# Self-attention and cross-attention rewritten together: values projected token-major, loops unrolled, probabilities and context values split in halves

**Trace summary.** How to read it: one execution, slowest core, us unless ns; L and a number is a source line. 1 busy time by engine, 2 the same in 40 slices (tenths; PEclk the granted TensorE clock), 3 DMA queues, 4 the chain that set the end, 5 groups by cost and what they waited for, 6 DMA issues and landing times. The chain is left out here.

```text
span 2537.6 us, 37651 instructions
## 1 busy us (share of the span) xinstructions
PE 2307.2 (91%) x13236; PEld 1409.0 (56%) x13236; DVE 1546.3 (61%) x1761; ACT 1150.5 (45%) x1195; POOL 1721.4 (68%) x776
## 2 busy tenths in 40 slices
PE   6579999999999999999999999999497999797999
PEld 5434444444444444444444444444296777597888
DVE  4266666666666667666666666666185777577222
ACT  4224444444444445444444444444243555444454
POOL 7227777777887788888888788878443888634111
PEclk9979999999999999999999999999798999998999
DMA  4311211112111111111211211121353344352000
GB/s 130 104 54 45 70 53 61 59 52 66 63 50 46 64 58 61 46 57 59 67 46 54 62 67 46 54 63 38 121 202 128 129 151 155 127 213 75 17 25 25
DMA packets 119699, 194.33 MB, mean 77 GB/s; under 512 B 36497, under 2 KB 87441, under 8 KB 115537
## 3 DMA queue, kind: packets, MB, share of 16 engines
q1 hardware_dynamic: 119632, 193.46, 22.8%
HBM read 95.37 MB, written 46.66 MB: 56 GB/s over the span
## 5 line engine op out<-in xcount | busy, mean ns | idle before, releaser
L1037 POOL TENSOR_TENSOR sums<-sums,probs 128x1024 f32<-128x1024 f32 x384 | 996.9, 2596 | 282.8 <-ACT probs L854 263.8
L940 DVE TENSOR_REDUCE maxima<-tops 128x2 f32<-128x1024 f32 x512 | 625.5, 1222 | 298.0 <-PE tops L792 297.9
L854 ACT ACTIVATE probs<-scores 128x2048 f32<-128x2048 f32 x256 | 480.8, 1878 | 422.6 <-PE scores L812 369.1
L824 PE MATMUL o_ps<-probs,v_tokens 128*64 128x512 f32 x2048 | 494.2, 604 | 0.0
L792 PE MATMUL tops<-k_hi,q_hi 64*128 64x512 f32 x1024 | 259.7, 504 | 67.4 <-DVE maxima L940 65.4
L824 PEld LDWEIGHTS o_ps<-probs,v_tokens 128*64 128x64 f32 x2048 | 130.2, 136 | 226.0 <-issue 207.4
L792 PEld LDWEIGHTS tops<-k_hi,q_hi 64*128 64x128 f32 x1024 | 96.9, 186 | 238.5 <-issue 125.1
L1032 POOL TENSOR_TENSOR sums<-probs 128x1024 f32<-128x1024 f32 x64 | 180.8, 2825 | 42.6 <-ACT probs L854 42.6
L807 PE MATMUL scores<-q_hi,k_lo 64*128 64x512 f32 x1024 | 204.9, 396 | 0.0
L807 PE MATMUL scores<-q_hi,k_hi 64*128 64x512 f32 x1024 | 204.2, 395 | 0.6 <-ACT probs L854 0.2
L807 PE MATMUL scores<-q_lo,k_hi 64*128 64x512 f32 x1024 | 204.3, 395 | 0.0
(11 more groups left out here) (176 smaller groups left out, 4542.9 us busy)
## 6 DMA issues: line engine op xcount, KB each, us to landing
q_rotated<-q_rows SPq DMA_DIRECT2D x64, 256.0 KB, 2.3
k_rotated<-k_rows SPq DMA_DIRECT2D x64, 256.0 KB, 4.0
divisor<-inv_d SPq DMA_DIRECT2D x64, 256.0 KB, 3.8
o_self<-o_raw SPq DMA_DIRECT2D x32, 512.0 KB, 4.2
po_o_raw<-o_self SPq DMA_DIRECT2D x16, 1024.0 KB, 4.8
ca_q_swapped<-ca_q_rows SPq DMA_DIRECT2D x64, 256.0 KB, 2.4
o_cross<-ca_o_sb SPq DMA_DIRECT2D x32, 512.0 KB, 3.1
pc_o_raw<-o_cross SPq DMA_DIRECT2D x16, 1024.0 KB, 4.8
```

The costliest lines, as they stand in the source:

```text
L824: mm = nc.tensor.matmul(o_ps[head[h]], v[u][:, 2 * kp + j, head[h]], probs[s % 2][:, j, h], start=(s % 4 == 0 and j == 0), stop=(s % 4 == ...
L854: nc.scalar.activation(probs[s % 2][:], scores[:], ACT.Exp, scale=SCALE).then_inc(s_exp.sem, 1)
L940: nc.vector.tensor_reduce(maxima[:, qt // 4, j, :, qt % 4:qt % 4 + 1], tops[:], AX.X, ALU.max) \
L1037: nc.gpsimd.tensor_tensor(sums[hf][:], sums[hf][:], probs[s % 2][:, j], ALU.add) \
```

**Timings so far.**

| | before |
|---|---|
| median of 3 runs | 2545.75 us (2539.41 to 2545.94) |
| the profiled execution's own time | 2539.36 us |
| its span | 2537.6 us |
| busy in the span | PE 2307.2 (91%), DVE 1546.3 (61%), ACT 1150.5 (45%), POOL 1721.4 (68%) |
| exponentials of self-attention (one in each of 256 steps) | 63 in 700 to 1100 us, 62 in 1100 to 1500 us |
| busy in 2000 to 2100 us (cross-attention) | PE 94.69, DVE 70.06, ACT 53.29, POOL 90.24 |
| exponentials of cross-attention (one per pair) | 27 in 2000 to 2200 us |
| product with the values in cross-attention, 2000 to 2200 us | 108 matmul records (four per pair), 50.8 us busy |

**Task.**

```python
B, N, D = 4, 1024, 256            # x; the context is (4, 64, 192)
H, DH = 16, 64
def _attn(xq, ctx, wq, wkv, wo, bo):
    q = _heads(xq @ wq)
    k, v = jnp.split(ctx @ wkv, 2, axis=-1)
    k, v = _heads(k), _heads(v)
    q, k = _rope(q, sq, cq), _rope(k, sk, ck)
    sim = jnp.einsum('bhnd,bhmd->bhnm', q, k) * DH ** (-0.5)
    a = jax.nn.softmax(sim, axis=-1)
    o = jnp.einsum('bhnm,bhmd->bhnd', a, v)
    return o.transpose(0, 2, 1, 3).reshape(...) @ wo + bo

attn_in = _adaln(x, cond, ln1...)
x = _attn(attn_in, attn_in, sa_wq, sa_wkv, sa_wo, sa_bo) + x      # self-attention
cross_in = _adaln(x, cond, ln1...)
x = _attn(cross_in, _ln(context, ...), ca_wq, ca_wkv, ca_wo, ca_bo) + x
ffn_in = _adaln(x, cond, ln2...)
x = gelu(ffn_in @ ff_w1 + ff_b1) @ ff_w2 + ff_b2 + x
```

**Modification.** Self-attention. The weights of queries and keys (`wqk`) and of the values (`wv`) become separate tiles. The values of two pairs are projected together and token-major: the activations are the stationary operand, 256 columns of `wv` move, and the transpositions go away. The negated maxima are added by four matmuls of 64 rows rather than of 32. One of the two small reductions of `combine` goes. DVE reads both maxima of a step first and does its other work behind them; `low(0)` and `low(1)` (the rounding halves of queries and keys) and `rope_add(0)` move to other steps. The rotated rows `z` get a wait for their swap. The hardware loop is written out.

Cross-attention. The turned probabilities are split in halves (ACT the high one, DVE the low one, as the last operation of its step), the start phase makes the values of the context in halves, and the product with them becomes three fp32r matmuls per half instead of one float32 matmul. The tiles for keys and values of the context are eight instead of four, loaded three pairs ahead instead of one.

```diff
+RING = 2 * B
@@ phase_start, vector engine: the low halves of the context's values @@
+                def v_low(r):
+                    after(dve, s_vhi, r, 4)
+                    for par, h in v_places:
+                        nc.vector.tensor_tensor(v_target(r, par, h, 1), v_source(r, par, h),
+                                                as_f32(v_target(r, par, h, 0)), ALU.subtract).then_inc(s_vlo.sem, 1)
@@ phase_self_attention @@
-        jobs = (("vturn", 0, 1), ("turn", 1, 0), ("vturn", 1, 1), ("sum", 1, -1), ("proj", 0, 2), ("proj", 1, 2),
-                ("proj", 2, 2), ("proj", 3, 2), ("proj", 4, 2), ("turn", 0, 1), ("proj", 5, 2), ("sum", 0, 0))
-        early = {1: 1, 2: 3, 3: 5, 6: 9, 7: 11}
-        late = {0: 0, 1: 2, 2: 4, 3: 6, 4: 7, 5: 8, 6: 10}
+        jobs = (("proj", 0, 2), ("turn", 1, 0), ("sum", 1, -1), ("proj", 1, 2), ("proj", 2, 2), ("proj", 3, 2),
+                ("turn", 0, 1), ("v", 0, 2), ("sum", 0, 0), ("v", 1, 2))
+        early = {2: 2, 7: 8}
+        late = {0: 0, 1: 1, 2: 3, 3: 4, 4: 5, 5: 6, 6: 7, 7: 9}
...
-        def run(eng, body):
-
-            for t in range(-2, HP - 2):
-                body(t, t % 2)
-            with eng.Fori(HP // 2 - 1, PAIRS // 2 - 1) as it:
-                for u in range(2):
-                    body(2 * it + u, u)
-            for t in range(PAIRS - 2, PAIRS + 1):
+        def run(body):
+
+            for t in range(-2, PAIRS + 1):
                 body(t, t % 2)
@@ tensor engine @@
+                def values(i, p):
+                    g = p // 2
...
+                    for c in range(2):
+                        first = (p // HP) * N + (4 * (p % 2) + 2 * i + c) * P
+                        steps = [(x, w, k) for k in range(KD)
+                                 for x, w in split_products(keep.xt_hi, keep.xt_lo, wv_hi, wv_lo)]
+                        for m, (x, w, k) in enumerate(steps):
+                            mm = nc.tensor.matmul(work[:, 2 * c * P:2 * (c + 1) * P], x[:, k, first:first + P], w[:, k],
+                                                  start=(m == 0), stop=(m == len(steps) - 1))
+                    mm.then_inc(s_vproj.sem, 1)
...
-                    elif kind == "vturn":
-                        if i == 0:
-                            after(pe, s_zread, p, 6)
-                        for c in range(4):
-                            mm = nc.tensor.transpose(work[:, c * P:(c + 1) * P],
-                                                     vt[:, (4 * i + c) * P:(4 * i + c + 1) * P], keep.ident[:])
-                        mm.then_inc(s_vturn.sem, 1)
...
-                            rows = slice(32 * (2 * h + j), 32 * (2 * h + j) + 32)
-                            mm = nc.tensor.matmul(scores[:, j, h], fold[rows], neg[hf][rows], start=False, stop=True)
+                            mm = nc.tensor.matmul(scores[:, j, h], fold[head[h]], neg[hf][head[h]], start=False, stop=True)
@@ scalar engine @@
                 def rows(i, p):
                     after(act, s_proj, p, i + 1)
-                    dst = (z + [vt])[i // 2][:, half(i % 2)]
-                    nc.scalar.activation(dst, work[:], ACT.Copy).then_inc(s_zread.sem, 1)
+                    if i % 2 == 0 and real(p - 1):
+                        act.wait_ge(s_swap[i // 2].sem, s_swap[i // 2].at(p - 1, 2))
+                    nc.scalar.activation(z[i // 2][:, half(i % 2)], work[:], ACT.Copy).then_inc(s_zread.sem, 1)
@@ vector engine @@
                 def body(t, u):
                     for s in range(STEPS):
                         top(t, s, 0)
-                        if s == 0 and real(t + 1):
-                            low(0, t + 1, 1 - u)
-                        if s == 1 and real(t):
-                            negated(t, 1)
...
-                        top(t, s, 1)
-                        if s == 0 and real(t):
-                            combine(t, 1)
-                        if s == 1 and real(t + 1):
-                            low(1, t + 1, 1 - u)
+                        top(t, s, 1)
+                        if s == 0:
+                            if real(t + 2):
+                                rope_cos(0, t + 2)
+                            if real(t):
+                                combine(t, 1)
+                        if s == 1:
+                            if real(t):
+                                negated(t, 1)
+                            if real(t + 1):
+                                low(0, t + 1, 1 - u)
+                        if s == 2:
+                            if real(t + 2):
+                                rope_cos(1, t + 2)
+                            if t % 2 == 0 and split(t + 2) and t + 2:
+                                low_v((t + 2) // 2)
+                        if s == 3:
+                            if real(t + 2):
+                                rope_cos(2, t + 2)
+                            if real(t + 1):
+                                low(1, t + 1, 1 - u)
+                            if real(t - 1):
+                                reciprocals(t - 1)
...
@@ phase_cross_attention @@
-                    b = t % B
-                    wait(s_pv, t - B, 1)
+                    b = t % RING
+                    wait(s_pv, t - RING, 1)
...
-                    if real(t + 1) and t + 1:
-                        load(t + 1)
+                    if t >= 0 and real(t + 3):
+                        load(t + 3)
...
-                        mm = nc.tensor.matmul(o_ps[:, halves[i]], v[t % B][:], p[t % 2][:, halves[i]], start=True, stop=True)
+                        parts = split_products(v[t % RING][:, 0], v[t % RING][:, 1], p_hi[t % 2][:, halves[i]],
+                                               p_lo[t % 2][:, halves[i]])
+                        for n, (w, x) in enumerate(parts):
+                            mm = nc.tensor.matmul(o_ps[:, halves[i]], w, x, start=(n == 0), stop=(n == 2))
...
-                        nc.scalar.activation(p[(t - 1) % 2][:], turned[:], ACT.Copy).then_inc(s_p.sem, 1)
+                        nc.scalar.activation(p_hi[(t - 1) % 2][:], turned[:], ACT.Copy).then_inc(s_phi.sem, 1)
...
+                    if real(t - 1):
+                        after(dve, s_phi, t - 1, 1)
+                        done(dve, s_pv, t - 3, 1)
+                        nc.vector.tensor_tensor(p_lo[(t - 1) % 2][:], turned[:], as_f32(p_hi[(t - 1) % 2][:]), ALU.subtract) \
+                          .then_inc(s_plo.sem, 1)
```

More of the change, by code:

```diff
@@ L559, in _ @@
                         low_weights(g - 1)
+                    for r in rounds.get(g, ()):
+                        v_low(r)
                 cosines(0)
@@ L643, in work_read @@
                 t, n = (t, n - 1) if n else (t - 1, len(jobs) - 1)
-                if isinstance(t, int) and t < -2:
+                if t < -2:
                     return
@@ L672, in wait @@
                 def wait(counter, r, n):
-                    if not isinstance(r, int) or counter.at(r, n) > 0:
+                    if counter.at(r, n) > 0:
                         after_sp(sp, counter, r, n, keep.s_carrier)
[L676 to L693, removed]
-                        sp.dma_start(as_f32(tile[:]).rearrange("p k z m -> p (k z m)"), src).then_inc(s_w.sem, 16)
@@ new lines, in qk_store, with v_store @@
+                def qk_store(p):
+                    wait(s_qkhi, p, 1)
+                    wait(s_qklo, p, 1)
+                    for part, tile in enumerate((wqk_hi, wqk_lo)):
+                        sp.dma_start(wqk_split[p, part], as_f32(tile[:]).rearrange("p k z m -> p (k z m)")) \
+                          .then_inc(s_qkout.sem, 16)
+                def v_store(g):
+                    wait(s_vhi, g, 1)
+                    wait(s_vlo, g, 1)
+                    for part, tile in enumerate((wv_hi, wv_lo)):
+                        sp.dma_start(wv_split[g, part], as_f32(tile[:]).rearrange("p k m -> p (k m)")) \
+                          .then_inc(s_vout.sem, 16)
@@ new lines, in qk_weights, with v_weights @@
+                def qk_weights(p):
+                    wait(s_qkout, HP - 1, 2)
+                    wait(s_proj, p - 1, 4)
+                    for part, tile in enumerate((wqk_hi, wqk_lo)):
+                        sp.dma_start(as_f32(tile[:]).rearrange("p k z m -> p (k z m)"), wqk_split[p % HP, part]) \
+                          .then_inc(s_wqk.sem, 16)
+                def v_weights(g):
+                    wait(s_vout, HP // 2 - 1, 2)
+                    wait(s_vproj, 2 * g - 1, 2)
+                    for part, tile in enumerate((wv_hi, wv_lo)):
+                        sp.dma_start(as_f32(tile[:]).rearrange("p k m -> p (k m)"), wv_split[g % (HP // 2), part]) \
+                          .then_inc(s_wv.sem, 16)
@@ L706, in body @@
                 def body(t, u):
+                    g = (t + 2) // 2
+                    if t % 2 == 0 and real(t + 2) and not split(t + 2):
+                        v_weights(g)
                     if real(t - 1):
@@ L709, in body @@
```

(17 more changed lines are left out.)

289 lines of the change are left out of this document (164 added, 125 removed).

**Forecast.** PE was taken to bound both attention phases. From 2546 us, about 80 us for self-attention and 12 for cross-attention were subtracted, giving 2454, stated as 2455 us, with a range of 2395 to 2520.

**After the run.** The edit saved 5.0% of the run time.

The changed kernel takes 2414.56 us (median of 4 runs, 2409.98 to 2418.19) against 2542.58 us of the kernel before beside it: a ratio of 0.9497 with a 95% interval of 0.9475 to 0.9519, 5% faster. Forecast were 2455 us and a range of 2395 to 2520. The profiled execution took 2409.98 us, its span is 2408.2 us. Here is its page, cut to the busy times and the slices.

What follows compares the result with a forecast made beforehand.

Steps and rivals of the forecast that it cites:

- PE bounds both attention phases: Both attention phases: PE sets the pace, hardly ever idle in self-attention and at 94.7 us of 100 in cross-attention.
- The fold of 64 rows: Self-attention: adding the maxima as two pairs of 64 rows takes 0.46 us instead of 0.54, saving 20 us in all.
- The values projected token-major: Self-attention: the transpositions of the values go, saving 42 us, less up to 25 us for twice as many half-length matmuls.
- DVE reading both maxima first: Self-attention: removes over half of the 57.8 us for which PE waited for DVE, 35 us.
- The written-out loop and ACT's freed time: Self-attention: the loop written out and two evacuations fewer a pair on ACT may give 10 us more.
- Cross-attention: 32 pairs: earlier loads and the split product together bring only about 12 us, with DVE, POOL and PE near 7 us a pair.
- The eight context tiles with loads three pairs ahead: Cross-attention: earlier loads remove the wait for the context, 11.4 us in 27 pairs, some 13 us in all.
- the split product: Cross-attention: three fp32r passes instead of float32's four save PE some 0.4 us a pair; DVE pays 1.2 us more.
- low halves and larger stores: Start phase: pays a few us for them.
- The side of the risk: Self-attention: PE waits for `work` about 0.5 us in each of 256 steps, costing 128 us: 2580 us; chance of slower 0.08.

Runs made afterwards that it cites:

- another kernel: The kernel before with DVE reading the maxima mostly first and the 64-row fold, keeping the old table of twelve jobs: 2549.25 us, ratio 1.003.

**Why the prediction was right in direction and range, and what it had wrong.**

The main cause of the measured 128 us lies in self-attention, 107 us of it by the starts of the exponentials. The kernel before was held there by a round between PE and DVE and not by PE's work alone. PE's two scans of a step go through one PSUM tile, each must be read by DVE before the next, and DVE's program put other operations between the readings, some of which themselves waited for ACT and for the job that PE had just done. DVE stood 8.7 us a pair in front of the cosine products before and 0 after; a pair (two heads of one batch item) went from 51.1 to 47.6 us. With the negated maxima added in the old way, by matmuls of 32 rows, the changed kernel took 2439.6 us and still had 81 of the 107 us; the 64-row form carries the other 26. The carrier of the 81 us is the joint change of the table of jobs (the small pieces of work in PE's single work tile: ten instead of twelve, one in most steps, the values projected token-major) and of DVE's order (both maxima of a step read first). The order doesn't do it alone: with the old table and the maxima first as far as that table allows, the kernel took 2603.1 us (ratio 1.0234, 1.0194 to 1.0274), slower than before. The table needs an order that frees the scans early: with the new table and the second maximum read behind the step's other work, the kernel took 2694.1 us (1.0619, 1.0594 to 1.0644). That order is later than the old one, though; the new table with exactly DVE's old order wasn't run, so what the table gives alone isn't shown. The old table can't have both maxima first in every step: where a step has two jobs in the single work tile, the second waits for a reading by DVE, and PE's second scan comes behind it.

Step by step:

- "PE bounds both attention phases", read from a busy share of 91 to 95%. This step failed for self-attention. Giving the kernel before the cheaper 64-row form of adding the negated maxima (the fold) gained 6 us, where the same form was worth 25 in the changed kernel, and its pair went only from 51.1 to 51.0 us; scores and scans took 1.14 us a pair less of PE's time, 0.88 came back behind the fold, and the wait for the maxima grew from 65.4 to 78.6 us over the span. PE was nearly always busy because its waits were short, not because it alone set the pace.
- The fold of 64 rows, forecast at 0.08 us a step and 20 us. The mechanism was right and the term short: undoing it in the changed kernel cost 25 us, a pair 48.7 us instead of 47.6. The 0.08 us is right as far as it goes: the 32-row form begins 0.10 us later (0.33 against 0.23 us behind the last score matmul) and is itself 0.02 us shorter (0.44 against 0.46). I read only up to the scan. What follows that scan comes another 0.10 us later (0.43 against 0.33), so the form costs 0.18 us a step. The Trainium skill, "TensorEngine Tiling (Array Packing)", section "Key Properties", says that a change of the tiling mode, as opposed to the tile, drains TensorE. The traces agree: both gaps stand where the rows of the tile change, and in the changed kernel, where scores, fold and scan all use 64 rows, neither is there. Behind a scan that PE had to wait for, the 0.43 us is there with 64 rows too, so not every such 0.10 us is a change of rows.
- The values projected token-major, forecast as a saving of 42 us less a penalty of up to 25. The 42 took the duration of the transpositions, 0.66 us, where the distance of the starts is 0.59, which gives 38. The penalty wasn't there: in the timeline after, matmuls of 256 columns start 0.12 us apart and those of 512 columns 0.23 us, so twice as many of half the length cost the same. The 1.17 us of transpositions went, but projections and transpositions together fell by only 0.37 us a pair (11.23 to 10.87, waits behind them included) and by 0.67 with the 32-row fold, since a wait now stands in them. That two jobs leave the work tile is worth more: with both tables given the 64-row fold and nearly the same order of DVE, a pair took 51.5 us with the old table and 48.8 with the new one, 1.1 of it the transpositions' own time and 1.6 less waiting.
- DVE reading both maxima first, forecast at 35 us, "over half of the 57.8 us". This was sized by a row that shows the waits left in the kernel, and not what the order holds back. From the fold to the next scan a pair lost 1.74 us (0.66 in one step, 0.36 in three), 56 us over 32 pairs, and all of it went. It went with the order alone too, but there the time came back as waits elsewhere, and the kernel was 61 us slower. With the second maximum last the changed kernel lost 280 us.
- The written-out loop and ACT's freed time, forecast at up to 10 us. The loop alone gave 2.9 us with a ratio of 0.9988 (0.9976 to 1.0): nothing that can be told from zero. ACT's part wasn't measured alone.
- Cross-attention, forecast at 12 us in all, measured -21.0 us in the phase and +7.4 us at its start, 13.6 us net. The eight context tiles with loads three pairs ahead, put alone into the kernel before, took 11.8 us out of the phase (13 forecast), of which up to 4 can be chance, since kernels that share this phase took 225.5 to 229.6 us in it. They put 6.6 us before it: two more microseconds of memsets and the loads of three pairs delay the first queries. The step from 217.8 to 208.6 us goes with the split product, 0.3 us a pair where 0.4 were forecast. The cost at this phase's start was missed: with the earlier loads alone the kernel gained only 3.6 us.
- The 8.4 us by which self-attention reaches its first exponential earlier weren't forecast; a few us more were, for low halves and larger stores. They weren't isolated, and part can be chance: this stretch took 173.3 to 178.7 us in the four kernels that keep the old order and table, and 166.4 to 172.9 in the four with the new table.
- The side of the risk, that PE would wait for the work tile at half a microsecond a step. In the changed kernel's steady pairs it doesn't; four waits of up to 2.7 us, 10.7 us in all, stand in early pairs. In the old table with DVE's operations spread it does, 47.7 us for the negated maxima, and that kernel took 2562.0 us: the risk was real, and in the new table, where the negated maxima have their step's work tile to themselves, that wait is gone.

So the total came out at 128 us instead of 91. The largest part of the gap is the DVE term, 56 us where 35 were put down; the shorter stretch before the first exponential (8.4 us, not forecast), the fold (26 by the traces for 20) and the values (some 21 for 17) add to it, and the 10 us for loop and ACT are missing from it. The sum is in range in part by luck: I added savings on PE and waits on PE as if each stood alone, where a closed round of PE, ACT and DVE set the length of a step, and two of the terms, the fold and the order, gave 6 us and -61 us when they were made alone. What remains open is what the new table gives with DVE's old order.

**What to carry to other kernels.**

When an engine is busy nine tenths of a stretch and waits in many short pieces for one other engine, test whether it paces: take a little work from it, and see if the step shortens. In a round over a single buffer, put the reading that frees the buffer first in the reader's program, and put whatever waits for a third engine behind it; if the order of jobs on the producer forbids that, change the table of jobs first. The same change of form was worth 6 us in the old kernel, 25 in the new one and 54 in the old one with the reader's order changed, so parts of such a change should not be priced or rejected one by one.

**What the runs showed of the hardware that I had not expected.**

- A product with the values took 3.68 instead of 1.94 us after PE had waited 2.72 us for DVE, with a granted clock of 0.50 (1.2 GHz) in the six microseconds around it. Such a wait can cost more than itself, but need not: in another kernel PE waited 2.96 us in 25 pairs, and the clock fell at five of these waits. In ten steady pairs of the changed kernel, with waits of 0.8 us at most, it stayed at 1.00.
- DVE and POOL lengthen each other, and by how much is set by where in a step they meet. The rounding half of the queries took 2256 ns before and 3350 ns after with the same shape, the sine product on POOL about 2.37 us before (in the stretch from 800 to 1000 us) and 3.29 us after. With DVE's long operations back in their old steps and nothing else of the changed kernel touched, they took 1.22 and 2.38 us. The same DVE sum of two tiles of 128x1024 took from 1.21 to 3.41 us in that one kernel. Spreading DVE's work doesn't lengthen POOL's by itself: in the old table with the work spread the sine product stayed at 2.38 us. The rounding half in the changed kernel, the same operation with the long operations back in their old steps, and the sine product in the changed kernel:

```profile
666.86 3.35 DVE L1020 TENSOR_TENSOR q_lo<-q_rotated,q_hi 128x1024 fp32r<-128x1024 f32 x1
...
671.76 1.21 DVE L1020 TENSOR_TENSOR q_lo<-q_rotated,q_hi 128x1024 fp32r<-128x1024 f32 x1
...
680.58 3.36 POOL L1094 TENSOR_TENSOR q_rotated<-q_rotated,sin 128x1024 f32<-128x1024 f32 x1
```

  The Trainium skill, "SBUF — State Buffer", section "SBUF: two separate sides", calls the port pair of DVE and GpSimd an exclusive lock, taken by a DVE operation with two SBUF inputs against a GpSimd operation that reads SBUF. The longer times are in accord with it: the 3.35 us are near the 1.21 of the rounding by itself and the 2.37 of a POOL operation together. No run here took POOL away to show it.
- Matmuls of 256 and of 512 columns cost nearly the same per column, 0.12 and 0.23 us from start to start, with a new weight load for each.
